# Gate rows, last sums and low halves in another order in a fused adaLN block

### What does this kernel compute?

```
mod = (silu(c) @ wmod).reshape(8, 6, 1, 512)
sa, ca, ga, sb, cb, gb = mod[:, 0], ..., mod[:, 5]
ga, gb = sign(ga) * max(|ga|, 0.25), the same for gb
lin(x, W, A, B) = x @ dequant(W).T + (x @ A.T) @ B.T
def block(x):
    attn = (lin_q(x) + lin_k(x) + lin_v(x)) / 3
    x1 = x + lin_o(attn)
    h = silu(lin_g(x1)) * lin_u(x1)          # 1792 hidden units
    return x1 + lin_down(h)
x = x + ga * block(layernorm(x) * (1 + ca) + sa)
h = layernorm(x) * (1 + cb) + sb
x = x + gb * ((silu(h @ Wg.T) * (h @ Wu.T)) @ Wd.T)
```

### What does the change do?

The rows of the gates (`mod_wide` 4 and 5) move on TensorE to a place right behind the sums of unit 1, into bank 0, where the modulation columns stood; their weights are loaded ahead of sequences 2 and 3 of x, and fold 0 waits until VectorE has copied the rows out. Fold 0, fold 1 and fold 2 each move later, fold 2 behind the sums of unit 3; the transpose of LayerNorm tile 3 comes after the last fold and uses banks 4 and 5. VectorE takes the low half of unit 2 after the last products, and the first clip of the MLP behind the folds. GpSimd interleaves low halves and normalises otherwise. ScalarE modulates tile 1 later among its squares, and in the MLP tiles it copies the high half of a hidden tile ahead of squares that stood before it.

```diff
         qkv_bank, wo_bank = bank[4], bank[5]
-        mod_bank, row_bank = bank[0:2], bank[6]
+        mod_bank, row_bank = bank[0:2], bank[0]
         x1_bank = [bank[0], bank[1], bank[7]]
...
         def ln_bank(L):
+            if isinstance(L, int) and L == 3:
+                return bank[4:6]
             if isinstance(L, int) and 4 <= L < NB:
...
             load_codes_a(3)
+            for n in range(4, 6):
+                load_wmod(n)
             load_x(2)
             load_x(3)
-            for n in range(4, 6):
-                load_wmod(n)
             for g, (a, b) in enumerate(((0, 0), (1, 0), (0, 1))):
...
 
-            for c in range(2):
-                ln_power(c, 4)
-                ln_normalise(c, 0)
-                ln_normalise(c, 1)
-            for b in range(3):
-                ln_low(b, b, hT)
+            ln_power(0, 4)
+            ln_normalise(0, 0)
+            ln_normalise(0, 1)
+            ln_low(0, 0, hT)
+            ln_power(1, 4)
+            ln_normalise(1, 0)
+            ln_low(1, 1, hT)
+            ln_normalise(1, 1)
+            ln_low(2, 2, hT)
             ln_power(2, 4)
...
             ln_power(3, 4)
+            ln_normalise(3, 0)
             ln_low(4, 4, hT)
-            ln_normalise(3, 0)
             ln_low(5, 5, hT)
             ln_normalise(3, 1)
-            for b in range(6, NB):
-                ln_low(b, b, hT)
+            ln_low(6, 6, hT)
+            ln_low(7, 7, hT)
             with pool.Fori(0, HALF) as m:
...
                         ln_modulate(0, 0)
-                    if i == 0 and u == 3:
+                    if i == 3 and u == 3:
                         ln_modulate(1, 1)
-                    if i == (3 if u == 3 else 5):
+                    if i == (4 if u == 3 else 5):
                         attn_high(u - 1)
...
             attn_high(3)
-            square_m(0, 0)
             for ht in range(KT):
...
             x1_high(0, 0)
+            square_m(0, 0)
             x1_high(0, 1)
+            square_m(0, 1)
             x1_high(0, 2)
-            square_m(0, 1)
             x1_high(0, 3)
...
                         square_m(m + 1, 3)
-                        square_m(m + 1, 4)
-                    if tg == 3 and start:
-                        square_m(m + 2, 0)
-                        square_m(m + 2, 1)
                     hidden_high(n, s, hid[:, slot, :, tg * GT:(tg + 1) * GT])
                     if tg == 0 and finish:
+                        square_m(m + 1, 4)
                         square_m(m + 1, 5)
...
                     if tg == 3 and start:
-                        square_m(m + 2, 2)
+                        for i in range(3):
+                            square_m(m + 2, i)
 
...
             clip_a(3, 2)
+            mod_gates()
             ln_first(1)
...
             product_a(3, 0)
+            product_a(3, 1)
+            product_a(3, 2)
             attn_low(2)
-            product_a(3, 1)
-            mod_gates()
-            product_a(3, 2)
-            clip_m(0, 0, codesZ)
             attn_low(3)
...
             ln_moments(2)
+            clip_m(0, 0, codesZ)
+            x1_low(0, 0)
             linear_m(0, 0, codesZ)
-            for k in range(3):
-                x1_low(0, k)
+            x1_low(0, 1)
+            x1_low(0, 2)
             ln_first(3)
...
                 pe.wait_ge(ln_xn, 2 * L + 2)
-                wait(pe, ln_mod, 0 if isinstance(L, int) and L == 4 else L)
+                wait(pe, ln_mod, 0 if isinstance(L, int) and 3 <= L <= 4 else L)
                 for k in range(KT):
...
             pe.wait_ge(modT_ready, 2)
-            pe.wait_ge(rows2_ready, 1)
-            fold(0)
-            ln_transpose(1, xin[:, 1])
-            fold(1)
-            prep_attn(2)
-            pe.wait_ge(ln_mod, 2)
             mod_wide(4, row_bank)
             mod_wide(5, row_bank)
-            fold(2)
+            ln_transpose(1, xin[:, 1])
+            pe.wait_ge(rows2_ready, 1)
+            pe.wait_ge(row_done, 1)
+            fold(0)
+            prep_attn(2)
+            fold(1)
             prep_lora(3)
-            pe.wait_ge(row_done, 1)
             ln_transpose(2, xin[:, 2])
             prep_sums(3)
+            fold(2)
+            fold_last()
             ln_transpose(3, xin[:, 3])
-            fold_last()
 
...
                     if i == 2:
-                        pe.wait_ge(ln_mod, 4)
+                        pe.wait_ge(ln_mod, 3)
                     for h in range(KT):
...
                     if (tg, k) == (1, 2):
+                        pe.wait_ge(ln_mod, 4)
                         pe.wait_ge(put_mlp, 192)
...
```

### What did one profiled run look like?

How to read it: one execution, slowest core, us unless ns; L and a number is a source line. 1 busy time by engine, 2 the same in 40 slices (tenths; PEclk the granted TensorE clock), 3 DMA queues, 4 the chain that set the end, 5 groups by cost and what they waited for, 6 DMA issues and landing times.

```text
span 876.4 us, 12126 instructions
## 1 busy us (share of the span) xinstructions
PE 845.9 (97%) x3938; PEld 393.3 (45%) x3938; DVE 479.2 (55%) x592; ACT 362.2 (41%) x445; POOL 243.7 (28%) x175
## 2 busy tenths in 40 slices
PE   4898999999999899999999999999999999999998
PEld 4433544444444344444444444444444444444443
DVE  6999765877777655667777348872121222212212
ACT  8895755666666200266666211113303302311320
POOL 2465732322222000022332223443403312321330
PEclk9999999999999999999999999999999999999999
DMA  8965020234542552122220507670020001001001
GB/s 314 350 161 157 1 72 1 76 99 102 103 101 80 141 156 84 49 72 73 72 72 1 216 25 151 148 168 0 7 79 35 0 25 48 0 12 60 0 0 48
DMA packets 57020, 73.54 MB, mean 84 GB/s; under 512 B 38144, under 2 KB 40064, under 8 KB 55328
## 3 DMA queue, kind: packets, MB, share of 16 engines
q1 hardware_dynamic: 56992, 73.18, 29.8%
HBM read 59.81 MB, written 4.96 MB: 74 GB/s over the span
## 4 chain that ended last, share of the span: by engine, by line
PE 65%; DMA 1%; POOL 0%; DVE 0%; SPq 0%; issue 0%; ACT 0%; POOLq 0%; DVEq 0%; ACTq 0%
PE bank L1311 22%; PE bank L1107 11%; PE bank L1108 11%; PE bank L1109 11%; PE lora_bank L1327 10%; DMA weights_region<-gates 1%; PE lora_bank L1174 0%; POOL scratch_region L498 0%; SPq L391 0%; DVE weights_region L1063 0%; PE lora_bank L1176 0%; POOL hidden_region L465 0%; DVE scratch_region L970 0%; DVE weights_region L1066 0%; ACT hidden_region L579 0%
## 5 line engine op out<-in xcount | busy, mean ns | idle before, releaser
L465 POOL TENSOR_TENSOR hidden_region<-scratch_region,hidden_region 128x512 f32 x112 | 149.9, 1338 | 502.3 <-ACT hidden_region L579 502.3
L970 DVE SCALAR_TENSOR_TENSOR scratch_region<-bank,scratch_region 128x512 f32<-128x512 f32 x112 | 77.5, 692 | 229.9 <-PE bank L1311 146.1
L1311 PE MATMUL bank<-x_region,dequant_region 128*128 (+1 forms) x896 | 194.0, 379 | 0.0
L1107 PE MATMUL bank<-x_region,weights_region 128*128 128x512 f16 x448 | 169.8, 379 | 0.0
L1108 PE MATMUL bank<-x_region,weights_region 128*128 128x512 f16 x448 | 169.8, 379 | 0.0
L1109 PE MATMUL bank<-x_region,weights_region 128*128 128x512 f16 x448 | 169.8, 379 | 0.0
L535 ACT ACTIVATE dequant_region<-dequant_region 128x1536 f32<-128x1536 f32 (+1 forms) x101 | 152.7, 1544 | 38.7 <-DVE dequant_region L730 34.9
L579 ACT ACTIVATE hidden_region<-scratch_region 128x512 f32 (+1 forms) x112 | 70.2, 627 | 176.6 <-DVE scratch_region L970 176.6
L1311 PEld LDWEIGHTS bank<-x_region,dequant_region 128*128 x896 | 87.7, 98 | 105.7 <-issue 0.3
L1327 PE MATMUL lora_bank<-down_weights_region,hidden_region 128*128 128x512 f16 x448 | 97.5, 379 | 1.2 <-DVE weights_region L1063 1.2
L1107 PE MATMUL bank<-down_weights_region,hidden_region 128*128 128x512 f16 x224 | 84.9, 379 | 2.6 <-POOL hidden_region L465 2.6
(11 more groups left out here) (133 smaller groups left out, 796.7 us busy)
## 6 DMA issues: line engine op xcount, KB each, us to landing
dequant_region<-in_scales_m SPq DMA_DIRECT2D x28, 384.0 KB, 5.1
z_region<-in_codes_m SPq DMA_DIRECT2D x9, 768.0 KB, 6.6
z_region<-in_codes_a SPq DMA_DIRECT2D x4, 1024.0 KB, 10.6
z_region<-in_x SPq DMA_DIRECT2D x8, 512.0 KB, 4.1
weights_region<-in_x SPq DMA_DIRECT2D x16, 256.0 KB, 2.7
dequant_region<-gates SPq DMA_DIRECT2D x16, 256.0 KB, 6.4
weights_region<-gates SPq DMA_DIRECT2D x16, 256.0 KB, 3.9
out<-weights_region SPq DMA_DIRECT2D x16, 256.0 KB, 2.0
```

Of the source, the lines that this page charges most:

```text
L465: pool.tensor_tensor(dst[:, 1], hidden_row[:, s], dst[:, 0], ALU.subtract).then_inc(hid_lo, 1)
L970: dve.scalar_tensor_tensor(hidden_row[:, s], up_bank[s], scale, hidden_row[:, s], ALU.mult, ALU.mult)\
L1107: pe.matmul(dst, lhs[0], rhs[0], start=first, stop=False)
L1311: last = pe.matmul(bk.rearrange("p (t n) -> p t n", t=4), F_gu[:, 2 * i + s, g, k * P:(k + 1) * P], h2T[:, bass.ds(4 * tg, 4), a, k], star ...
```

### What were the times without the change?

| what | value |
|---|---|
| time, median of 3 | 878.4 us (878.01 to 878.64) |
| the profiled execution | 878.23 us, span 876.4 us, mean granted clock 0.996 |
| TensorE (PE) busy | 845.9 us, 97% |
| VectorE (DVE) busy | 479.2 us, 55% |
| ScalarE (ACT) busy | 362.2 us, 41% |
| GpSimd (POOL) busy | 243.7 us, 28% |
| TensorE busy in the first 140 us | 117.36 us |

### What happened to the run time?

New time over old: 0.9970, so close to no change.

| | kernel before | changed kernel |
|---|---|---|
| time, median of 8 | 878.41 us (878.01 to 880.17) | 875.87 us (875.01 to 877.75) |
| ratio | | 0.9970, interval 0.9959 to 0.9981 |
| profiled execution | 878.23 us, span 876.4 us | 875.01 us, span 873.2 us |
| first x1 matmul on TensorE | 84.70 us | 87.91 us |
| TensorE's wait in the x1 stage | 2.02 us | none |

The kernel is 0.3% faster, 2.5 us by the medians and 3.2 us by the spans of the two profiled executions.

What follows compares the result with a forecast made beforehand. TensorE was taken to set the time, busy 97% of the span, with its stalls ahead of the last stage adding directly. Terms +1.0 - 3.4 - 2.6 = -5.0 gave 873.4 us, taken as 873.8 for a remainder; range 870.8 to 876.8.

Steps and rivals of the forecast that it cites:

- a small loss at the front: Up to TensorE's first x1 matmul: the new order delays it from 84.70 to near 85.5 us; +1.0 us, between -1 and +3.
- the wait in the x1 stage with its half clock: TensorE's 2.02 us wait for LayerNorm tile 5's low half and 1.7 us of slow clock go; -3.4 of 3.7 us.
- the wait ahead of the first down projection: TensorE's 2.61 us wait for the last hidden low half goes entirely once ScalarE copies before two squares; -2.6 us.
- The chain: Front: VectorE's products end near 73.3 us, unit 3's sums near 79.3, third fold near 81.9, first x1 near 85.5.
- half a sentence: Front: a TensorE idle in 70 to 74 us may also restart at half clock; no size given.
- a remainder: X1 stage: some of the second wait may stay, so 873.8 us was taken instead of 873.4.
- The clip's removal: Front, VectorE: the 4.63 us clip no longer stands between the last attention sums and their low halves; no separate gain given.

### Why the prediction came out, and where it was short

The forecast was 873.8 us in a range of 870.8 to 876.8; 875.87 us was measured, with two of the eight times above the range (877.53 and 877.75 us). The forecast gain was 5.0 us, of which 2.5 came. The sum had three terms: a small loss at the front (+1.0 us), the wait in the x1 stage with its half clock (-3.4 us), and the wait ahead of the first down projection (-2.6 us).

**The main cause of the gain is in two places far behind the gates' rows.** With ScalarE's high half ahead of its squares alone, the kernel took 875.77 us against 878.37 (-2.6 us). With GpSimd's normalise ahead of the low half of LayerNorm tile 4 alone, it took 875.79 us against 878.37 (ratio 0.9965, -3.1 us). With neither of them, so that only the new order of the front stood, it took 880.92 us against 878.37 (ratio 1.0035, +3.1 us). The three add up to -2.6 us; -2.5 was measured for the whole. Each of them has an interval of 1.0 to 1.4 us to either side, so that the sum comes so close is partly luck. As the change stands, its front is a loss that the two other parts more than pay for.

**The down projection: right.** The forecast took the whole wait of 2.61 us, because ScalarE did the last high half behind two squares that nothing needed at once. In the changed kernel the last high half starts at 284.35 us and not at 288.48, and TensorE has no wait there. In the profiled execution of the kernel before, the granted clock stayed 1.00 behind this wait, so its length was all that it cost.

**The x1 stage: right, in size too.** The forecast was that a normalise moved into idle time of GpSimd ends TensorE's wait of 2.02 us and with it 1.7 us of half clock (a granted clock of 0.66 over 5 us). By the traces, x1 starts 3.2 us later than before the change, and VectorE's low half near 125 us comes at 124.77 us against 125.26, 0.5 us sooner; so the stage gave back 3.7 us. The Trainium skill's page "TensorE: Matmul & The Clock Gate", section "What's actually happening", says that a clock gate sets TensorE to 1.2 or 2.4 GHz by how busy it has recently been; by that rule a removed wait can be worth more than its length, and the trace agrees here (2.02 us of wait, 3.7 us gained). It is not so behind every wait: with the front alone changed, the same wait of 2.0 us was followed by a granted clock of 1.00.

**The front: the direction was right, the size was the step that failed.** The loss was forecast as 1.0 us, with bounds from -1 to +3, and it was 3.2 us by the start of x1 (87.91 us against 84.70). The time of the front alone says 3.1 us, but its profiled execution came to that by another way: 4.7 us lost up to x1, and 1.7 us of half clock spared in the x1 stage. The chain was named as it then ran: VectorE's last products, the low half of unit 2, unit 3's lora part and sums, the third fold, x1. Two of its terms were too small:

- VectorE's products ended at 74.1 us (69.29 + 4.82) and not at 73.3, +0.8 us.
- TensorE stood still for 4.93 us in front of that chain and restarted at half clock: the granted clock was 0.66 in 75 to 80 us, 0.34 x 5 = 1.7 us. The forecast told of this in half a sentence and left it out of the sum, though TensorE had already paid 1.7 us for a wait of only 2.02 us at 110 us in the kernel before.

Together that is +2.5 us, against a difference of 2.4 us between the 85.5 us forecast for the start of x1 and the 87.91 measured. What kept the total in its range was its width, and a little caution behind the front: 0.3 us less than the full 3.7 in the x1 stage and 0.4 us kept as a remainder. With all three put right the forecast is 873.8 + 2.2 - 0.7 = 875.3 us, and the profiled execution took 875.01.

**The cause of the loss is one place on VectorE.** In the kernel before, the low half of unit 2 stood ahead of the second products, and TensorE could prepare unit 3's banks while VectorE multiplied. The change put it behind all of them. The lora part of unit 3 and the transpose of tile 2 need none of these products, but waited for the last one, and the sums and the third fold stood behind them in TensorE's order. With this low half put back ahead of the last four products, and everything else as changed, the kernel took 869.53 us against 878.37 before and 875.87 with the change: x1 started at 82.49 us. So the rest of the new front is worth 2.2 us (84.70 to 82.49), and the one misplaced low half turned that into a loss of 3.2. It was not the wait for the gates' rows: with their copy moved ahead of a clip, fold 0 started 1.1 us sooner, TensorE's wait for the low half grew from 4.9 to 7.4 us and the time was 875.64 us, the same.

The clip's removal did not show in the changed kernel. It had stood ahead of the last low halves, for which TensorE waited 1.55 us before the change; with the change VectorE has no clip there until 89.52 us, but stands idle for 6.29 us until unit 3's sums have come. With the low half put back, TensorE has neither this wait nor the one of 1.37 us ahead of x1, and only one of 0.68 us for the last product. That is 2.2 us less of waiting, the size by which x1 then starts sooner, but other terms moved too and no run took the clip out alone. A blocker taken out of a chain gives nothing if the same change delays what the chain waits for.

### What carries over to other kernels?

Where a producer is the limiting engine, put the small operation that frees a buffer for the next engine ahead of its long operations and not behind them; 1.2 us of VectorE's work in the wrong place cost 6.3 us here. Price a new idle stretch of TensorE at its length, and at its length plus the half clock that a like wait was followed by in the traces, as bounds: here waits of 2.0 to 2.9 us cost nothing more in some executions and up to 1.7 us more in others, and the longer ones of 4.9, 6.2 and 7.4 us cost 1.7, 3.0 and 2.9 us more (x1 started 13.1, 14.4 and 14.3 us after their ends). And judge a change of many moves part by part: here two small moves earned 5.7 us, and the large one in front of them lost 3.1 us.

### What did the runs show of the hardware that was not expected?

**The same wait of TensorE is followed by half clock in one execution and by full clock in another.** Ahead of the first down projection TensorE waits 2.61 us both in the kernel before and in the one with only GpSimd's part of the change, and the instructions there are the same. The stretch right behind the wait, in the kernel before and then in the other:

```profile
291.00:294.00 3.00, 3.00 (x16) 1.35 (x15) 2.54 (x5) 0.00 (x0) 0.00 (x0) 1.00 0.00 0
```

```profile
288.00:291.00 3.00, 3.00 (x8) 1.06 (x7) 1.97 (x4) 0.00 (x0) 0.00 (x0) 0.50 0.00 0
```

In the first TensorE starts 16 matmuls in 3 us, in the second 8; over 280 to 300 us the second has granted clocks of 0.90 and 0.93, which is 1.7 us lost.

The mean granted clocks of the six executions of that kernel tell the same: 0.998 in the three of 874.2 to 874.5 us, 0.996 in the three of 877.0 to 877.4 us. A step of 0.002 is 1.75 us of 876. So of the 2.8 us between its two groups, one such stretch is 1.7, and a start of x1 that was 1.0 us later than in the kernel before is most of the rest. That is read from one profiled execution of the upper group; the lower group was not profiled.

The 17 times of the kernel before that were taken beside these runs fall in three groups too: 877.0 to 877.4 us at a mean clock of 0.998, 878.0 to 878.5 at 0.996, and 880.0 to 881.3 at 0.994. In the changed kernel the clock goes with the time as well, from 875.01 us at 0.996 to 877.75 us at 0.991. In the profiled executions of the kernel before and of the changed kernel the granted clock falls short of full by the same sum over the span, 3.4 us (0.17, 0.17 of 10 us in one; 0.09, 0.08, 0.17 in the other), so these two can be compared.

**VectorE and GpSimd slow each other, and which of them loses is not always the same.** The kernel before in its timeline, at the place where GpSimd writes the low halves of tiles 0 and 1 beside VectorE's last products of unit 3:

```profile
69.43 4.66 POOL L460 TENSOR_TENSOR hidden_region<-scratch_region,hidden_region 128x1024 f16<-128x1024 f32 x2
...
70.05 5.79 DVE L753 SCALAR_TENSOR_TENSOR x_region<-down_weights_region,x_region 128x512 f32<-128x512 f32 x4
```

The same place with only ScalarE's part of the change, which runs 200 us later and cannot touch it:

```profile
70.88 9.59 POOL L460 TENSOR_TENSOR hidden_region<-scratch_region,hidden_region 128x1024 f16<-128x1024 f32 x2
71.31 2.48 DVE L751 SCALAR_TENSOR_TENSOR x_region<-down_weights_region,x_region 128x512 f32<-128x512 f32 x4
```

In the first, VectorE takes 5.79 us for its four products and GpSimd 4.66 us; in the second VectorE takes 2.48 and GpSimd 9.59. With VectorE idle (at 75.58 us with only GpSimd's part of the change) the two low halves take 4.20 us. In the second, one low half alone took 7.51 us: it ended 2.0 us after VectorE had finished four products and three clips.

This second course holds TensorE up: ScalarE's modulation waits for GpSimd's low half, and the transpose of tile 3 waits 2.0 us for that. x1 starts at 87.04 us and not at 84.70, but this execution was already late before, as VectorE copied the gates' rows at 70.71 us and not at 69.44; that leaves about 1 us for the second course. With only GpSimd's part it was a normalise that lost, 8.31 us for one, and there the transpose of tile 3 waited 3.7 us and x1 started at 85.73 us.

The Trainium skill's page "SBUF — State Buffer", section "SBUF: two separate sides", has VectorE and GpSimd share a pair of ports by an exclusive lock, which whichever starts first holds for its whole instruction while the other is blocked. The two traces agree in that one engine nearly keeps its pace while the other is held up. They do not show it ending with one instruction, as GpSimd's low half was held up through seven of VectorE's. No run here separates the ports from another cause.
